# The end of an attention stage: the last two heads kept on chip, inverse sums spread pair by pair, and the output projection started between the last weighings

## What was changed

The last body leaves the hardware loop, on TensorE and on VectorE, and is written out. Heads 14 and 15 (groups 56 to 63 of four steps) are weighed into partitions 96 to 127 of their bank, four tiles side by side. Their value matrices are padded so that head 14 fills the first 16 of these rows and head 15 the other 16. VectorE copies head 14's groups (32 partitions x 512) from PSUM to `headsT` and adds head 15's groups to it. The reciprocal is taken per pair, and GpSimd spreads it per pair, six steps into the next one; VectorE does it for the last pair. The projection moves into the same block: four tiles before the last weighing but one, four between the last two, and the rest behind.

```diff
@@ shared
+    inverse = sb("c_inverse", [P, CH, TILES, HEADS // CH, HD])
+    DIRECT = (HEADS - 2) * TILES // GROUP
+    psT2 = psS[:, 0, :].rearrange("p (u c t) -> p u c t", u=2, t=P)
+    psO2 = psS[:, 1, :].rearrange("p (u n) -> p u n", u=2)
@@ tensor, weigh
-                rows = slice(QUADS * (j % GROUP), QUADS * (j % GROUP + 1))
+                direct = isinstance(n, int) and n >= DIRECT * GROUP
+                rows = slice(P - QUADS, P) if direct else slice(QUADS * (j % GROUP), QUADS * (j % GROUP + 1))
+                t0 = j % GROUP * P if direct else 0
...
-                    last = nc.tensor.matmul(psO[rows, bank, 0:P], vh[:, q, c // 2, c % 2, u, :],
+                    last = nc.tensor.matmul(psO[rows, bank, t0:t0 + P], vh[:, q, c // 2, c % 2, u, :],
@@ tensor, order (project(i) holds the transpose of tile i and the matmuls of tile i - 1)
             steps(0, True)
-            with pe.Fori(1, BODIES) as b:
-                steps(b, False)
-            for j in range(SUMMED):
-                if j < TURNED:
-                    turn(BODIES, j - TURNED)
-                weigh(BODIES, j - SUMMED)
+            with pe.Fori(1, BODIES - 1) as b:
+                steps(b, False)
+            steps(BODIES - 1, False)
+            for j in range(TURNED):
+                turn(BODIES, j - TURNED)
+                weigh(BODIES, j - SUMMED)
+            pe.wait_ge(s["s_taken"], 2 * HEADS * TILES)
+            pe.wait_ge(s["r_wide"], PAIRS)
+            for i in range(GROUP):
+                project(i)
+            weigh(BODIES, TURNED - SUMMED)
+            for i in range(GROUP, 2 * GROUP):
+                project(i)
+            weigh(BODIES, TURNED - SUMMED + 1)
+            for i in range(2 * GROUP, TILES + 1):
+                project(i)
@@ gpsimd, among the steps
+                if place == WIDEN_AT and pair:
+                    pool.wait_ge(s["summed"], pair)
+                    nc.gpsimd.tensor_copy(heads_inverse(pair - 1), inverse_sums(pair - 1)).then_inc(s["r_wide"], 1)
@@ sync
-                for a in range(GROUP):
-                    sp.dma_start(headsT[r0:r0 + HD, h // (HEADS // CH), (t * GROUP + a) * P:(t * GROUP + a + 1) * P],
-                                 saved[QUADS * a:QUADS * a + HD, m % SAVED, :]).then_inc(s["o_direct"], 16)
...
+                if place == LATE_FETCH_AT and pair == PAIRS - 1:
+                    fetch(2 * pair - 2)
+                    fetch(2 * pair - 1)
...
-            for h in range(HEADS - 4, HEADS - 1):
-                fetch(h)
-            for m in range(HEADS * TILES // GROUP - MOVE_LAG // GROUP, HEADS * TILES // GROUP):
-                move(m)
@@ vector, save
+                if isinstance(m, int) and m >= DIRECT:
+                    t0 = m % (TILES // GROUP) * BLK
+                    target = headsT[P - QUADS:P, CH - 1, t0:t0 + BLK]
+                    if m < DIRECT + TILES // GROUP:
+                        nc.vector.tensor_copy(target, psO[P - QUADS:P, j // GROUP % 2, :]).then_inc(s["o_saved"], 1)
+                    else:
+                        dve.wait_ge(s["o_saved"], m)
+                        nc.vector.tensor_tensor(target, psO[P - QUADS:P, j // GROUP % 2, :], target, ALU.add).then_inc(s["o_saved"], 1)
+                    return
@@ vector, keep_sums
-                nc.vector.tensor_scalar(all_sums[:, one, :].rearrange("p a t -> p (a t)"), sums[:, q, :], 1.0, None, ALU.mult).then_inc(s["summed"], 1)
+                nc.vector.reciprocal(all_sums[:, one, :].rearrange("p a t -> p (a t)"), sums[:, q, :]).then_inc(s["summed"], 1)
@@ vector, order
-            with dve.Fori(1, BODIES) as b:
+            with dve.Fori(1, BODIES - 1) as b:
                 steps(b, False)
-            for j in range(-2 * GROUP, 0, GROUP):
-                save(BODIES, j)
+            steps(BODIES - 1, False)
+            save(BODIES, -2 * GROUP)
             keep_sums(BODIES, -1)
             dve.wait_ge(s["summed"], PAIRS)
-            nc.vector.reciprocal(all_sums[:, :, :], all_sums[:, :, :]).then_inc(s["r_wide"], 1)
...
+            nc.vector.tensor_copy(heads_inverse(PAIRS - 1), inverse_sums(PAIRS - 1)).then_inc(s["r_wide"], 1)
+            dve.wait_ge(s["biased"], TILES)
+            dve.wait_ge(s["o_back_in"], (HEADS - 2) * 16)
+            dve.wait_ge(s["o_saved"], HEADS * TILES // GROUP - 1)
+            for i in range(3 * GROUP):
+                residual(i)
+            save(BODIES, -GROUP)
+            dve.wait_ge(s["o_saved"], HEADS * TILES // GROUP)
+            for i in range(3 * GROUP, TILES + 1):
+                residual(i)
```

More of the change, by code:

```diff
@@ L774, in stage_attention @@
         "quantised q_rows rows_tr rows_back rows_out0 rows_out1 rows_out2 rows_out3 consts q_in0 q_in1 q_late v_loaded scored0 scored1 s_taken bias_ready exp_done "
-        "p_tr p_back pv_done summed d_tr0 d_tr1 d_tr2 d_tr3 pool_chain o_saved o_moved0 o_moved1 o_moved2 o_moved3 o_back_in o_direct r_wide o_tr o_back out_done added scale_ready biased").split()}
+        "p_tr p_back pv_done summed d_tr0 d_tr1 d_tr2 d_tr3 pool_chain o_saved o_moved0 o_moved1 o_moved2 o_moved3 o_back_in r_wide o_tr o_back out_done added scale_ready biased").split()}
     def load_queries(sp, pair, r, tokens, ready):
@@ L970, in stage_attention @@
     SAVED = 4
-    LOAD_AT, SCALE_AT = 8, 12
+    LOAD_AT, WIDEN_AT, SCALE_AT = 8, 6, 12
     LOADS = 6
-    FETCH_AT = 13
+    FETCH_AT, LATE_FETCH_AT = 13, 17
     QUADS = P // GROUP
@@ L986, in stage_attention @@
     saved = sb("c_saved", [P, SAVED, P])
-    inverse = scores[:, :, :].rearrange("p c (i h d) -> p c i h d", i=TILES, h=HEADS // CH)
+    inverse = sb("c_inverse", [P, CH, TILES, HEADS // CH, HD])
+    oT = sb("c_oT", [P, 2, CH, P])
+    DIRECT = (HEADS - 2) * TILES // GROUP
     sc = ctx.enter_context(ExitStack())
@@ L997, in at, with inverse_sums, heads_inverse @@
         return b * PER_BODY + j, pair, q, j % PER_PAIR, j % PER_PAIR // TILES, j % TILES
+    def inverse_sums(pair):
+        return all_sums[:, pair, :].rearrange("p (u i) -> p i u", u=2).unsqueeze(3).to_broadcast([P, TILES, 2, HD])
+    def heads_inverse(pair):
+        h = 2 * pair % (HEADS // CH)
+        return inverse[:, 2 * pair // (HEADS // CH), :, h:h + 2, :]
     def score_row(j):
@@ L1051, in steps, with project @@
                         weigh(b, j - SUMMED)
+            def project(i):
+                if i < TILES:
+                    if i >= 2:
+                        pe.wait_ge(s["o_back"], i - 1)
+                    for c in range(CH):
+                        last = nc.tensor.transpose(psT2[:, i % 2, c, :], inverse[:, c, i, :, :].rearrange("p h d -> p (h d)"), ident[:, :])
+                    last.then_inc(s["o_tr"], 1)
+                if i:
+                    j = i - 1
+                    pe.wait_ge(s["o_back"], j + 1)
+                    if j >= 2:
+                        pe.wait_ge(s["added"], j - 1)
+                    for c in range(CH):
+                        last = nc.tensor.matmul(psO2[:, j % 2, 0:DIM], oT[:, j % 2, c, :], wp[:, c, :],
+                                                start=(c == 0), stop=(c == CH - 1))
+                    last.then_inc(s["out_done"], 1)
             steps(0, True)
-            with pe.Fori(1, BODIES) as b:
+            with pe.Fori(1, BODIES - 1) as b:
                 steps(b, False)
-            for j in range(SUMMED):
-                if j < TURNED:
-                    turn(BODIES, j - TURNED)
+            steps(BODIES - 1, False)
+            for j in range(TURNED):
+                turn(BODIES, j - TURNED)
                 weigh(BODIES, j - SUMMED)
+            pe.wait_ge(s["s_taken"], 2 * HEADS * TILES)
[8 more added lines that the diff above has]
+                project(i)
         @block.gpsimd
@@ L1066, in load @@
                     pool.wait_ge(s["pv_done"], (pair - 1) * PER_PAIR)
-                nc.gpsimd.tensor_copy(vh[:, q, :, :, :, 0:HD], values[:, :, :, pair * 2 * HD:(pair + 1) * 2 * HD]
-                                      .rearrange("p c z (u d) -> p c z u d", u=2)).then_inc(s["v_loaded"], 1)
+                of_pair = values[:, :, :, pair * 2 * HD:(pair + 1) * 2 * HD].rearrange("p c z (u d) -> p c z u d", u=2)
+                if pair < PAIRS - 1:
+                    nc.gpsimd.tensor_copy(vh[:, q, :, :, :, 0:HD], of_pair).then_inc(s["v_loaded"], 1)
+                else:
+                    nc.gpsimd.memset(vh[:, q, :, :, 1, 0:HD], 0.0)
+                    nc.gpsimd.tensor_copy(vh[:, q, :, :, 0, 0:HD], of_pair[:, :, :, 0, :])
+                    nc.gpsimd.tensor_copy(vh[:, q, :, :, 1, HD:2 * HD], of_pair[:, :, :, 1, :]).then_inc(s["v_loaded"], 1)
                 nc.gpsimd.tensor_copy(sq[:, q, 0, :, :], q_scale[:, :, pair * 2:pair * 2 + 2]).then_inc(s["pool_chain"], 1)
@@ L1093, in move @@
             def move(m):
-                h, t = m // (TILES // GROUP), m % (TILES // GROUP)
-                r0 = h % (HEADS // CH) * HD
                 sp.wait_ge(s["o_saved"], m + 1)
```

(28 more changed lines are left out.)

## The program it belongs to

```
q = fq_sym((x @ Wq + bq) * scale, axis=-1)      # 16 heads of 16, rounded to 8 bits
k = fq_sym(k, axis=-1);  v = fq_sym(v, axis=2)
attn = softmax(einsum('bhqd,bhkd->bhqk', q, k))  # 2048 x 2048 per head
attn = fq_unsigned(attn, axis=-1)                # 8 bits
out  = einsum('bhqk,bhkd->bhqd', attn, v)
x = x + (out heads side by side) @ Wp + bp
```

## Baseline

| | |
|---|---|
| time, median of 3 | 1842.8 us (1841.77 to 1843.31) |
| the profiled execution: its own time, its span | 1839.56 us, 1837.8 us |
| granted TensorE clock over the span | 0.938 |
| PE, DVE, ACT, POOL busy | 1490.9, 1334.0, 864.5, 359.6 us |
| attention's steps in the trace | about 612 to 1238 us |
| DVE busy in 1180 to 1229 us | 49.00 of 49.00 us |
| granted clock in 1239 to 1245, 1248 to 1256, 1256 to 1260, 1262 to 1279 us | 1.00, 0.69, 0.50, 1.00 |
| reciprocal of all 256 columns, at 1247.7 us | 1.75 us |
| GpSimd copy of 128x512 f16 (the values of a pair) | 0.61 us, 6 times |

### One profiled run, no edit

One profiled execution on the slowest core, in us unless ns is written; L12 is line 12 of the kernel. 1 busy time (PEld: TensorE's weight loads), 2 busy tenths in 40 slices (PEclk: granted clock), 3 DMA queues, 4 the chain that ended last, 5 costly groups with the idle time before them and its releaser, 6 DMA issues. The chain is left out here.

```text
span 1837.8 us, 34712 instructions
## 1 busy us (share of the span) xinstructions
PE 1490.9 (81%) x11492; PEld 989.4 (54%) x11492; DVE 1334.0 (73%) x2992; ACT 864.5 (47%) x1383; POOL 359.6 (20%) x595
## 2 busy tenths in 40 slices
PE   3476988999755888888788878886999499999990
PEld 2232366767633455555455545555655377777770
DVE  7889778787866999999899989996461133333336
ACT  5300211121026899999889889990211122222220
POOL 0000023232301311111111111110037433333330
PEclk9699989999987999999999999998799799999995
DMA  3120199000034999999999999993022499999987
GB/s 114 62 76 0 41 328 56 19 12 18 19 92 106 170 172 187 181 192 174 168 180 181 185 154 191 173 174 74 8 84 93 155 299 294 302 297 297 298 260 237
DMA packets 564782, 281.49 MB, mean 153 GB/s; under 512 B 469489, under 2 KB 540034, under 8 KB 563490
## 3 DMA queue, kind: packets, MB, share of 16 engines
q1 hardware_dynamic: 536722, 248.73, 62.8%
q0 software_dynamic: 8976, 24.65, 3.5%
q10 hardware_dynamic: 18944, 6.29, 1.6%
HBM read 120.48 MB, written 58.32 MB: 97 GB/s over the span
## 5 line engine op out<-in xcount | busy, mean ns | idle before, releaser
L1177 DVE TENSOR_SCALAR_CACHE_REDUCE c_scores<-c_psS,c_sq 128x1024 f32<-128x1024 f32 x256 | 313.1, 1278 | 24.2 <-PE c_psS L1016 13.0
L1177 DVE TENSOR_SCALAR_CACHE_REDUCE ctxT<-c_psS,c_sq 128x1024 f32<-128x1024 f32 x256 | 314.2, 1279 | 5.6 <-PE c_psS L1016 4.2
L1016 PE MATMUL c_psS<-c_kh,c_qh 48*128 48x512 bf16 x1024 | 201.6, 396 | 117.0 <-DVE c_scores L1177 57.8
L1145 ACT ACTIVATE c_counts<-c_scores,c_row 128x2048 int16<-128x2048 f32 x128 | 255.6, 1997 | 21.0 <-DMA c_countsD<-c_counts 15.6
L1145 ACT ACTIVATE c_counts<-ctxT,c_row 128x2048 int16<-128x2048 f32 x128 | 255.6, 1997 | 12.0 <-DMA c_countsD<-c_counts 10.4
L1041 PE MATMUL c_psO<-c_countsD,c_vh 128*32 128x128 f16 x3072 | 215.7, 220 | 0.0
L1733 DVE TENSOR_TENSOR d_b_hidden<-d_b_gate,d_psH 128x128 f32<-128x128 f32 x123 | 35.4, 288 | 236.6 <-ACT d_b_gate L1712 236.6
L1669 PE MATMUL d_psH<-d_colsT,d_wide 128*128 128x128 f32 x1476 | 184.9, 275 | 0.0
L1041 PEld LDWEIGHTS c_psO<-c_countsD,c_vh 128*32 128x32 f16 x3072 | 184.8, 97 | 0.0
L1076 POOL TENSOR_SCALAR c_row<-c_row 128x1 f32<-128x1 f32 x256 | 73.9, 289 | 555.2 <-DVE c_scores L1177 283.2
L1669 PEld LDWEIGHTS d_psH<-d_colsT,d_wide 128*128 128x128 f32 x1476 | 172.9, 188 | 0.6 <-issue 0.3
(11 more groups left out here) (244 smaller groups left out, 2286.3 us busy)
## 6 DMA issues: line engine op xcount, KB each, us to landing
d_wide<-in_wide_d SPq DMA_DIRECT2D x123, 496.0 KB, 3.8
d_rows_in<-sorted_x SPq DMA_DIRECT2D x123, 130.0 KB, 4.4
sorted_x<-zeros SPq DMA_DIRECT2D x1, 15744.0 KB, 59.6
ctxT<-sorted_y SPq DMA_DIRECT2D x16, 512.0 KB, 4.7
d_rest<-in_rest_d SPq DMA_DIRECT2D x123, 48.0 KB, 3.7
c_qh<-c_qT SPq DMA_DIRECT2D x14, 384.0 KB, 5.1
keys<-pk_packed ACTq DMA_DIRECT2D x16, 256.0 KB, 3.0
c_qT<-c_staged SPq DMA_DIRECT2D x16, 256.0 KB, 2.9
```

The lines of the kernel that those rows point to most:

```text
L1016: nc.tensor.matmul(psS[:, half, r * BLK:(r + 1) * BLK], qh[rows, q, u, i * P:(i + 1) * P], kh[rows, q, u, half * BLK:(half + 1) * BLK], st ...
L1145: nc.scalar.activation(counts[:, j % RING, :], score_row(j), ACT.Exp, bias=row[:, j % RING, 2:3], scale=-1.0, accum_out=sums[:, q, place:p ...
L1177: nc.vector.tensor_scalar(score_row(j)[:, half * HALFW:(half + 1) * HALFW], psS[:, half, :], sq[:, q, 1, i, u:u + 1], None, ALU.mult, ALU. ...
```

## Timing with the edit

New time over old: 0.9934, so faster.

The changed kernel takes 1827.88 us (median of 4, 1827.39 to 1831.38) against 1842.28 us before (median of 4). The ratio is 0.9934, with a 95% interval of 0.9916 to 0.9952: between 8.8 and 15.5 us faster, 12.2 us by the ratio. The span of the profiled execution fell from 1837.8 to 1826.4 us, by 11.4 us.

What follows compares the result with a forecast made beforehand. The prediction took VectorE to bound attention until the last score, with a chain through the projection behind it. Loop -6, end -12.5 and VectorE's added work +3.3 us summed to -15.2 us, near 1828 us, range 1820 to 1835.

Steps and rivals of the forecast that it cites:

- the end: Last attention step to the next layer: the projection starts earlier and at full clock, 29.3 instead of 41.8 us, 12.5 less.
- the loop's turn: Attention loop: one of two turns back goes, and with it VectorE's 6.2 us wait for scores; 6 us off.
- VectorE's added work: Attention steps, where VectorE is the bound: wider saves and small reciprocals add 3.3 us.
- the start: Behind the last step: the first projection starts 5 us after it instead of 18.2, at full clock.
- The rest, 24.3 us: First transpose to next layer: tiles 19.5, filling and draining 1.5, two weighings 2.6, last add 0.7 us.
- the same terms (19.5 + 1.5 + 0.7): Projection at the end: sixteen tiles 19.5 us, filling and draining 1.5, last add into the context about 0.7.
- the two weighings among the tiles: Projection at the end: two weighings put among its tiles cost 1.3 us each, 2.6 in the sum.
- six wide saves: VectorE in the steps: six saves grow from 128x128, 0.28 us, to 32x512, about 0.7 us; 2.5 us more.
- reciprocals: VectorE: eight small reciprocals replace copies, about 0.1 us more each, 0.8 us.
- GpSimd's spreading: GpSimd in the steps: spreading the inverse fits into its idle time of about 2 us a step, at no cost.
- The feared other side: Written-out body stalls on entry, 6 us; GpSimd's spreading costs 2 us in each of seven pairs: 1848 us; chance of slower 0.04.

## Looking back

### Why the prediction was right, and which of its terms were off

The prediction was 1828 us and the measured time is 1827.9 us. The mechanism held for the end, which gave nearly all of the gain; that the figure was met to 0.1 us is luck. The prediction added three terms, -6 us for the loop's turn, -12.5 us for the end and +3.3 us for VectorE's added work, in sum -15.2 us; the ratio of the runs says -12.2 us (8.8 to 15.5), the spans say -11.4 us. So each term has to be looked at by itself.

**The main cause.** The stretch from the last attention step to the next layer shrank from 41.8 to 30.5 us, 11.3 us. It was long because the last head's context left PSUM by way of SyncE, which issued sixteen small transfers one after the other (10.1 us), because VectorE inverted and spread all sums behind the last save (4.2 us, done 3.6 us ahead of the last transfer's issue), and because TensorE, idle for 8.9 us, then started the projection at half clock. Runs took these apart, in part two at a time, each read from one trace:

- Issuing the sixteen transfers from two queues, with the rest as before, shortened the stretch by 3.8 us: then the inverse was waited for.
- With the context of the last two heads written straight from PSUM and the inverse taken early, but the projection still in a block of its own, the stretch was 31.6 us, 10.2 of the 11.3 us. Against the two queues the first transpose came 4.2 us earlier, and from it to the next layer took 21.5 us at full clock instead of 23.7 us from half clock. By this difference the full clock at the start is worth some 2.2 us; 2.4 us came out where the changed kernel was made to start the projection at half clock (below).
- The projection inside the same block and between the last weighings gave the remaining 1.2 us. With all weighings first, in the same block, the stretch was 0.8 us longer, which is no more than it differs between kernels with the same end (41.8 to 42.6 us).

The prediction put this term at -12.5 us. Its miss is the start: it took 5 us from the last step to the first transpose and 6.2 us were measured, since the weighing ahead of it, the fourth of the last six, waited 1.26 us for transposed counts. In the kernel before that weighing did not wait, and the one behind it did. The wait goes with the written-out last body: with this body alone written out the same weighing waited 1.62 us, with all bodies written out 0.74 us, and with the loop kept and the transfers on two queues it did not wait; by what way is not shown. The rest, 24.3 us from there to the next layer, was measured at 24.25 us, partly by luck: with all weighings first the stretch from the first transpose on took 22.4 us where the same terms (19.5 + 1.5 + 0.7) say 21.7, so the two weighings among the tiles cost some 1.9 us and not 2.6.

**The loop.** The prediction took 6 us off for one turn back less. In the trace the 6.2 us around that turn are gone, with 1.2 us more in small waits elsewhere. Alone, the written-out last body shortened the steps by 7.0 us in the trace but the timed runs by only 2.9 us (0.7 to 5.0), and writing out all bodies, two turns less, by 6.6 us (4.0 to 9.2). This is the term that was over-sized: 3 us for a turn, not 6, is what the time shows. The trace with only the last body written out was that kernel's fastest of ten executions (1830.6 us, median 1836.5), which is part of the gap. A turn is not of one size either: over the eight traces that have one, TensorE stood still for 3.6 to 5.9 us, and three kernels with the same steps took 646.8 to 651.2 us for them. In the trace with all bodies written out the steps were 9.7 us shorter, but the last layer took 3.0 us longer. Why the time gains less than the wait is not shown.

**VectorE's added work.** The prediction said +3.3 us: 2.5 for six wide saves and 0.8 for reciprocals. Measured were 2.0 us (0.70 instead of 0.29 us each; only five fall ahead of the last step's end) and 1.2 us (0.35 instead of 0.18 us, seven in the steps). Cutting the saves back to 128 columns, which leaves out three quarters of two heads' context, made the steps 3.1 us shorter, 1.1 of it in smaller waits, and the kernel 1823.7 us.

**GpSimd's spreading** was called free. Its seven copies took 0.61 us each, in pauses of 2.1 us, and VectorE waited for none of them; only ScalarE's waits for GpSimd's offsets grew, from 1.2 to 2.9 us between 612 and 1240 us. The feared other side, 2 us a pair, did not come.

**What the spreading by pairs was for.** With the whole inverse back at the end, but ahead of the last save, the first transpose came only 1.5 us later, yet the stretch grew by 3.9 us: TensorE paused 1.33 and 1.32 us around one weighing, the clock fell to 0.50, and the projection began slowly. The timed ratios, 0.9953 (0.9937 to 0.9968) against 0.9934 (0.9916 to 0.9952), point the same way but overlap. The Trainium skill, page "TensorE: Matmul & The Clock Gate", section "What's actually happening", names these two levels, 1.2 GHz when idle and 2.4 GHz when busy; the 0.50 and 1.00 of the traces agree.

By the size that the timed runs support, -3 for the turn, and those of the traces, -11.3 for the end and +3.2 for VectorE's work, the sum is an estimate of about -11.1 us, inside the measured 8.8 to 15.5 us. The predicted 1828 us was met with a loop term twice too large and an end term 1.2 us too large.

### What to carry to other kernels

Where a stage ends in a chain, look at each thing that its last barrier waits for, and at how far the second stands behind the first: moving transfers to a second queue gave 3.8 us and stopped at the inverse; the rest came when the transfers were gone and the inverse stood ahead of the last weighings. Small transfers from one queue cost their issue one by one, here 0.63 us each. The cheap part of this change, keeping the last heads on chip and taking the inverse early, brought nine tenths of the gain at the end; the elaborate part, moving the projection in between the last weighings, one tenth, 1.2 us in one trace. And a long wait that a trace shows need not come back in full when it is removed: time it alone, over several executions.

### What the runs showed of the hardware

- A turn back of a hardware loop whose body holds 64 steps held TensorE for 4.8 us (3.6 to 5.9 us over the eight traces that have a turn), it then ran at 0.50 of its clock, and VectorE waited 6.2 us in all. Removing one turn gave 2.9 us of time, removing two 6.6 us. Entering the loop, leaving it, and code written out showed no such wait; with all bodies written out VectorE's longest wait for scores was 1.6 us.
- The granted clock fell to 0.50 after two pauses of 1.3 us with 1.1 us of work between, while one pause of 1.3 us in the changed kernel left it at 1.00. In the kernel before, pauses of 1.09 and 1.07 us around one weighing left it at 1.00 too, and so did 1.00 and 1.28 us with the transfers on two queues. With only the last body written out, 1.62 and 0.19 us around one weighing were followed by 0.50.
- Eight transfers issued by ScalarE and eight by SyncE ran side by side, 0.64 us each on SyncE. The Trainium skill, page "DMA: Bandwidth & Descriptors", section "Issuing engines are not separate DMA queues", says that issuing from several engines only saves the sequencer's time to initiate the transfers, which is usually small relative to the transfer itself. The trace agrees with the first half, 10.1 us of issuing became 5.1 us on SyncE. Here, with small transfers, that saved time was what the block's end waited for.
